# Writing the normalised rows of a two-block transformer on ACT in place of DVE

### What is the reference?

```python
def _layernorm(x, axis=-1, eps=1e-05):
    m = jnp.mean(x, axis=axis, keepdims=True)
    v = jnp.var(x, axis=axis, keepdims=True)
    return (x - m) / jnp.sqrt(v + eps)
...
    x = x + jnp.tanh(g_xattn[0]) * _L0_xattn_ref(_layernorm(x, axis=-1), ctx_1024, ...)
    x = x + jnp.tanh(g_ffn[0]) * _L0_ffn_ref(_layernorm(x, axis=-1), ...)
    x = x + jnp.tanh(g_xattn[1]) * _L1_xattn_ref(_layernorm(x, axis=-1), ctx_1024, mask_Bx1x1xS2_bf1, ...)
    x = x + jnp.tanh(g_ffn[1]) * _L1_ffn_ref(_layernorm(x, axis=-1), ...)
```

### What does the change do?

`norm_rows` moves from DVE's queue to ACT's. ACT computes `rstd*x + shift0` as an activation with scale and bias by partition, so `norm_scale` gets one more small instruction on DVE, `shift0 = -mean*rstd`, which counts the new semaphore `scaled`. ACT waits for it in front of each pair's rows. In the first block's loads the rows stand in front of the copies of the even chunk; in the first routing in front of `route_exp`; in the projections behind `blanked` and in front of the copy of the even chunk; in the second attention's loop behind `route_exp` at step 14 of a pair, where DVE had them.

```diff
+        shift0 = sb("shift0", [P, NT])
...
+            def norm_rows(n, t, slot, done):
+                act.wait_ge(scaled, n)
+                for s in range(t.stop - t.start):
+                    T = t.start + s
+                    ins = a.activation(XN[:, slot + s, :], X[:, T, 0:D], ACT.Identity, bias=shift0[:, T:T + 1],
+                                       scale=rstd[:, T:T + 1])
+                    if s % CT_TILES == CT_TILES - 1:
+                        ins.then_inc(done, 1)
+
             def load(c):
+                if c % 2 == 0:
+                    norm_rows(c // 2 + 1, pair(c // 2), pair(c // 2).start, xn_done)
                 act.wait_ge(xt_ps, c + 1)
...
                 elif step == "choose":
+                    norm_rows(NP + m + 1, pair(m), pair(m).start, rt[0]["xn"])
                     route_exp(0, m)
...
                     blanked(qmask[:, 1, :, :, :], q_blank)
+                if c % 2 == 0:
+                    norm_rows(2 * NP + c // 2 + 1, pair(c // 2), pair(c // 2).start, xn3)
                 act.wait_ge(x3t_ps, c + 1)
...
                     route_exp(1, k)
+                    norm_rows(3 * NP + k + 1, pair(k), slots(1, 2 * k).start, rt[1]["xn"])
...
-            def norm_rows(t, slot, done):
-                for s in range(t.stop - t.start):
-                    T = t.start + s
-                    ins = v_.tensor_scalar(XN[:, slot + s, :], X[:, T, 0:D], mv[:, T, 0:1], rstd[:, T:T + 1],
-                                           ALU.subtract, ALU.mult)
-                    if s % CT_TILES == CT_TILES - 1:
-                        ins.then_inc(done, 1)
-
-            def norm(t, slot, done):
+                v_.scalar_tensor_tensor(out=shift0[:, t], in0=mv[:, t, 0], scalar=-1.0, in1=rstd[:, t],
+                                        op0=ALU.mult, op1=ALU.mult).then_inc(scaled, 1)
+
+            def norm(t):
                 norm_scale(t)
                 tt(std[:, t], nwt[:, 0, 0:t.stop - t.start], rstd[:, t], ALU.mult)
-                norm_rows(t, slot, done)
...
-            def route_rows_normed(l, p):
-                if l == 1 and p >= 2:
-                    dve.wait_ge(pack_hi, NC + 2 * (p - 1))
-                norm_rows(pair(p), slots(l, 2 * p).start, rt[l]["xn"])
```

More of the change, by code:

```diff
@@ L262, in build @@
         fold_ps = sem("fold_ps")
-        xn_done = sem("xn_done")
+        xn_done, scaled = sem("xn_done"), sem("scaled")
         xt_ps, xt_done = sem("xt_ps"), sem("xt_done")
@@ L1238, in load @@
                 dve.wait_ge(x_in[c + 1], 32)
-                norm(pair(c // 2), pair(c // 2).start, xn_done)
+                norm(pair(c // 2))
                 if c == 0:
@@ L1477, in _ @@
                     route_choose(0, m)
-                    route_rows_normed(0, m)
                 elif step == "rows":
@@ L1568, in _ @@
                 dve.wait_ge(x_ff[0], 2 * p + 2)
-                norm(pair(p), pair(p).start, xn3)
+                norm(pair(p))
                 if p >= 1:
@@ L1624, in _ @@
                     route_choose(1, k)
-                k = pair_at(g, 14)
-                if k is not None:
-                    route_rows_normed(1, k)
                 k = pair_at(g, 15)
```

### What does the profiler show before the change?

The page is one execution under the profiler, slowest core; times in us unless marked ns, Lnnn a source line. Parts: engine busy times, 40 slices in busy tenths (PEclk is TensorE's granted clock), DMA queues, the critical chain, the costliest instruction groups (busy, mean ns, idle before and its releaser), DMA issues.

```text
span 929.0 us, 16361 instructions
## 1 busy us (share of the span) xinstructions
PE 536.5 (58%) x4815; PEld 435.1 (47%) x4816; DVE 456.7 (49%) x1518; ACT 280.1 (30%) x444; POOL 391.3 (42%) x438
## 2 busy tenths in 40 slices
PE   2588774323079899880456467464544102999970
PEld 2256563110068788770234356354433001888970
DVE  5673696643023233327662468778775620222224
ACT  1220011211034334333651277364554100322220
POOL 5111126656025565555000145165575562465660
PEclk9686876655589999995565578677565555999995
DMA  8999999123222222213224445233113112222218
GB/s 207 251 167 186 179 162 159 43 79 116 79 64 70 67 68 70 67 42 102 78 81 157 119 119 146 67 84 80 35 42 109 47 46 63 76 76 74 71 48 274
DMA packets 108272, 94.45 MB, mean 102 GB/s; under 512 B 11904, under 2 KB 96640, under 8 KB 108144
## 3 DMA queue, kind: packets, MB, share of 16 engines
q1 hardware_dynamic: 94144, 69.93, 34.8%
q0 software_dynamic: 9840, 21.60, 7.8%
q10 hardware_dynamic: 4224, 2.10, 0.8%
HBM read 46.15 MB, written 47.45 MB: 101 GB/s over the span
## 4 chain that ended last, share of the span: by engine, by line
PE 30%; DVE 24%; issue 14%; DMA 7%; another core or an unknown queue 7%; POOL 7%; ACT 5%; SPq 4%; DVEq 1%; ACTq 0%; POOLq 0%
PE PS L693 27%; POOL ys L471 4%; DVE work L1192 3%; DMA work<-ys 2%; DVE XN L1215 2%; DVE stats L1197 2%; DVE rtmp L1192 2%; POOL xs L460 2%; DMA k_parts<-work 1%; DVE X L1192 1%; DVE work L1598 1%; ACT work L1105 1%; DVE nwt L1204 1%; SPq L607 1%
## 5 line engine op out<-in xcount | busy, mean ns | idle before, releaser
L693 PE MATMUL PS<-work 128*128 128x36 f16 (+6 forms) x1376 | 108.5, 258 | 93.7 <-DVE work L1192 70.7
L471 POOL DMA_INDIRECT ys<-work x144 | 141.1, 980 | 34.0 <-issue 34.0
L693 PE MATMUL PS<-w,work 128*128 x1152 | 144.4, 278 | 14.2 <-issue 5.4
L693 PEld LDWEIGHTS PS<-w,work 128*128 128x128 f32 x1152 | 134.2, 192 | 24.0 <-issue 22.6
L693 PEld LDWEIGHTS PS<-work 128*128 128x128 f16 (+3 forms) x1376 | 86.7, 137 | 117.9 <-issue 83.2
L499 POOL TENSOR_TENSOR work<-XN,work 128x1024 f16<-128x1024 f32 x32 | 68.1, 2127 | 164.6 <-ACT work L1136 164.3
L1192 DVE TENSOR_TENSOR work<-PS,work 128x128 f32<-128x128 f32 (+4 forms) x130 | 51.1, 415 | 171.3 <-issue 69.4
L460 POOL DMA_INDIRECT xs<-pack,adr_i x96 | 94.6, 986 | 66.7 <-ACT pack L1039 36.6
L693 PE MATMUL PS<-work,w1h 128*128 128x256 f16 x576 | 102.0, 278 | 7.0 <-DVE work L1503 5.3
L1089 ACT ACTIVATE work<-PS,b 128x256 f32<-128x256 f32 x160 | 62.7, 477 | 107.5 <-PE PS L693 97.6
L693 PE MATMUL PS<-work,w1l 128*128 128x256 f16 x288 | 79.9, 277 | 0.0
(11 more groups left out here) (238 smaller groups left out, 867.2 us busy)
## 6 DMA issues: line engine op xcount, KB each, us to landing
xs<-zrow SPq DMA_DIRECT2D x8, 2210.0 KB
work<-xs SPq DMA_DIRECT2D x144, 65.0 KB
work<-ys SPq DMA_DIRECT2D x16, 512.0 KB, 4.6
k_parts<-work SPq DMA_DIRECT2D x24, 128.0 KB
q_parts<-w1l SPq DMA_DIRECT2D x24, 128.0 KB
w<-k_parts SPq DMA_DIRECT2D x8, 384.0 KB
work<-q_parts SPq DMA_DIRECT2D x8, 384.0 KB
work<-k_parts SPq DMA_DIRECT2D x32, 96.0 KB
```

The lines of the kernel that those rows point to most:

```text
L471: g.indirect_dma_start(ys[l], bass.IndirectOffsetOnAxis(xin[:, q, u, :].bitcast(U32)[:, D:D + 1], 0), yrow[:, q, u, :], None).then_inc(ff[ ...
L693: return t.matmul(o, lhsT, rhs, start=start, stop=stop, skip_group_check=True)
```

### How fast was the old version?

| | |
|---|---|
| median of 3 runs | 935.39 us (932.39 to 935.43) |
| the profiled execution | 930.76 us, span 929.0 us |
| busy in the span | PE 536.5 us (58%), DVE 456.7 us (49%), POOL 391.3 us (42%), ACT 280.1 us (30%) |
| chain that ended last, by engine | PE 30%, DVE 24%, issue 14%, DMA 7%, POOL 7%, ACT 5% |
| normalised rows on DVE (L1215) | 128 instructions, median 343 ns |
| busy from 110 us on: 100 to 140 us | DVE 31.92 of 40 us, ACT 4.68 of 40 us |
| busy in 440 to 500 us (three stretches of 20 us) | DVE 12.47, 14.81, 7.24 us; ACT 9.53, 13.64, 6.23 us |
| busy in 580 to 620 us | DVE 30.92 of 40 us, ACT 18.75 of 40 us |

### What did the forecast say?

The prediction priced the rows by their place in each engine's queue, with DVE bounding some stretches and ACT delaying the projections: 9 + 2 - 7 = +4 us, taken as +3 us after absorption, 938.5 us, range 930 to 946 us.

### Did it help?

New time over old: 1.0085, so slower.

| | before | after |
|---|---|---|
| median of 15 runs each | 937.23 us (931.48 to 944.28) | 946.15 us (938.51 to 949.99) |
| ratio | | 1.0085, 95% interval 1.0058 to 1.0112 |
| the profiled execution | 930.76 us, span 929.0 us | 945.73 us, span 944.0 us |

The kernel is 0.85% slower, 8.0 us by the ratio; the medians lie 8.9 us apart.

What follows compares the result with a forecast made beforehand.

Steps and rivals of the forecast that it cites:

- 7 us come back where DVE bounds the kernel: First routing and second attention: about 8 us of DVE's rows leave the chain of waits, 7 us counted as gained.
- the projections cost 8 to 9 us, three times near 3 us: Projections before the second attention: ACT's rows and PE's transposes delay third, fifth and seventh chunk near 3 us each, 8 to 9 us.
- ACT's row: All four places: a row on ACT with two operands of its own takes 0.3 us, eight take 2.4 us.
- 2 us in the loads: First block's loads: the fourth pair waits behind ACT's copy of pooled rows, each pair pays a handover; 2 us lost.
- some delay absorbed: After the projections: the loads of the queries that follow absorb some delay, so +4 us is taken as +3 us.

### Why the prediction came out as it did

Forecast were 938.5 us (+3 us) within 930 to 946 us, and slower by over 0.5% at 0.36, behind 0.47 for no such change. Measured were 946.15 us, just above the range, and a ratio of 1.0085: slower by over 0.5%. The kernel before took 937.23 us beside it, more than the 935.39 us from which the forecast started; on that base the ratio makes 943.3 us. The direction was right, the forecast size less than half of what it was.

**The main cause.** The change made the kernel slower because of one of its four places: ahead of the projections between the first experts and the second attention, ACT writes a pair's eight rows between its blanking of a mask buffer (or its copy of the previous projection) and its copy of the transposed chunk, for which PE waits. With that place alone on ACT the kernel took 947.06 us against 936.35 us before, ratio 1.0115; with that place alone back on DVE it took 935.53 us, ratio 0.9984. With the same rows on the same engine, but written one chunk earlier where ACT waits for PE anyway, it took 936.18 us, ratio 1.0011. So it was not the extra work on ACT, but where in its queue it stood.

**Wrong: 7 us come back where DVE bounds the kernel.** This is the step that failed. The chain of waits showed the rows for 2.06 and 2.13 us in the first routing and for 1.88 us twice in the second attention, and nearly all of it was counted as time that leaves. With the 2 us counted for the loads, the three places beside the projections were to gain 5 us. With these three on ACT and the projections' rows on DVE the ratio was 0.9984 (0.9954 to 1.0014): 1.5 us gained, at most 4.3 us.

- In the first routing about 4 us had been counted. With the rows on ACT there alone the ratio was 0.9985 (0.9956 to 1.0015), which has 0 and 4 us inside. The stretch stayed at 150.9 us, amid the 149.2 to 152.2 us with DVE's rows. In the changed kernel DVE waits 3.84 us for PE in the first pair, where it had waited for nothing. With the routing's rows alone on ACT that is 1.25 us, and there a lead of about 1 us in the first pair is gone by the third; what takes it up is open.
- In the second attention's loop 3.8 us had been counted. With the rows on ACT there alone the kernel took 933.04 us against 936.35 us, ratio 0.9961: 3.7 us, with 1.5 to 5.9 us in the interval. The stretch shortened by 2.6 to 3.6 us only. That the total matched is in part luck. Each of the first two pairs kept 1.5 us of 2.2 us, because the exponential now stands behind the rows in ACT's queue, GpSimd starts 0.73 us later, and a DVE multiply on the chain is held by that much longer (1.78 us in place of 1.05 us). And the chain of the kernel before held the rows for another 2.06 and 2.11 us in the third and fourth pair (at 697.80 and 729.44 us), which the forecast did not list; they gave next to nothing.

**Right: the projections cost 8 to 9 us, three times near 3 us.** Three delays make 3.1, 3.1 and 2.7 us (copy of the third, fifth and seventh chunk), and the first chunk adds 0.8 us. From the first row to the first exponential of the attention it took 95.5 and 95.7 us, against 85.4 to 87.7 us with DVE's rows. The mechanism was other than forecast, and that the size agreed is partly luck: four rows and the transposes were to stand in series, with the other four rows in their shade. In fact the copy stands behind all eight rows in ACT's queue, and they run without a gap from blanking to copy; the transposes end 0.28 us before the copy starts. It was also forecast that PE had transposed the third chunk before the blanking began; PE's transposes at 458.83 us ended 0.33 us after the blanking's start, which changes nothing, as the blanking took 7.02 us.

**Undersized: ACT's row.** It was estimated at 0.3 us, 2.4 us for eight. It takes 0.485 us, and eight take 3.20 us, 0.39 us from start to start, where DVE had 2.13 us. The nearest row, 0.265 us for 64 partitions, had no operand by partition. The Trainium skill, on the page "ScalarE: Activation LUTs", section "What ACT_TABLE_LOAD costs", states 186 ns and 0.833 ns an element with immediate scale and bias, about 93 ns more for each pointer operand, and an overlap of about 93 ns back to back. By that a row of 128 elements with two pointers takes 479 ns and eight are spaced at 386 ns (an estimate from that page); the trace agrees, with 484 ns in the median and 0.39 us.

**Beside the forecast: PE's clock.** In the kernel before, the projection of the fourth chunk ran at the full clock, and eight of its matmuls took 1.03 us in place of 1.85 us. The windows of the kernel before (us, busy by engine, granted clock, DMA):

```profile
472.60:474.50 1.90, 1.89 (x11) 1.38 (x12) 0.00 (x0) 0.00 (x0) 0.00 (x0) 1.00 0.13 29
```

and of the kernel after, same chunk:

```profile
483.00:485.10 2.10, 2.10 (x9) 2.10 (x10) 0.00 (x0) 0.00 (x0) 0.00 (x0) 0.50 0.14 35
```

That is 2.4 against 1.2 GHz, and about 1.8 us of the 11.4 us between the two profiles in this stretch (62.3 and 73.7 us). Against the kernel without such a chunk (64.1 us) the stretch is 9.6 us longer, which the delays account for. Among four kernels with DVE's rows three had one such fast chunk (62.3 us) and one had none (64.1 us); the two with ACT's rows behind the blanking had none, and the one with ACT's rows a chunk earlier had one. Whether the change takes the fast chunk away, or these two executions missed it, is not settled.

**Roughly right: 2 us in the loads.** The loads end 1 to 4 us later in the kernels whose loads are on ACT (115.3 to 116.3 us against 112.1 to 114.2 us). In the total, with that place alone on ACT, the ratio was 0.9997 (0.9958 to 1.0035), which neither shows nor excludes it.

**Right in kind: some delay absorbed.** One us was taken off for this. From ACT's last copied projection to the first exponential it took 23.1 us before and 22.0 us after, so 1.1 us were absorbed between these two profiles. Three other kernels with DVE's rows took 23.6, 25.3 and 25.4 us, so the size is not settled.

Put together by the runs alone, the projections' 10.8 us and the other three places' -1.5 us give 9.3 us, against 8.0 us measured for the whole (interval 5.4 to 10.5 us). The prediction had +9 for the projections, -5 for the rest and -1 for what is absorbed.

### What carries over to other kernels?

When work moves to an idle engine, look at what stands right behind it in that engine's queue: an engine can idle for more than half of a stretch (ACT was busy 29.4 of 62.7 us in the projections before) and still be the one that is waited for, and eight small instructions between a long one and a copy cost their full length. Search that queue for a wait on another engine and put the moved work there, if its inputs are ready by then; here this alone turned +0.85% into +0.1%. Time that the chain gives to an engine does not all leave with the work, and the chain has to be read to its end: of 7.9 us of rows on it in the second attention's loop less than half came back by the length of the stretch, and of 4.2 us in the first routing none that the stretch shows.

### What did the runs show of the hardware?

A DVE instruction can be held for the whole of a GpSimd one. In the timeline of the kernel after, GpSimd reads SBUF for 2.13 us, and a DVE multiply that starts 0.04 us later lasts as long:

```profile
603.97 2.13 POOL L500 TENSOR_TENSOR work<-XN,work 128x1024 f16<-128x1024 f32 x1 [5.96 <-ACT work L1151]
604.01 2.17 DVE L1208 TENSOR_TENSOR rtmp<-rtmp,rev 128x64 f32<-128x64 f32 x1
...
606.47 0.23 DVE L1208 TENSOR_TENSOR oh<-rtmp,rmax 128x64 f32<-128x64 f32 x1
```

DVE's multiply at 604.01 us ends 0.08 us after GpSimd, and another instruction of the same shape takes 0.23 us once GpSimd is done.

The multiply `rtmp<-oh,rtmp` (128x128) shows how much depends on the start. In the loop of the eight profiled kernels, wherever it started within GpSimd's 2.1 us it ended 0.15 or 0.16 us after GpSimd: 1.05 us long when it started 1.2 us in, 1.78 us long at 0.50 us in, and 1.98 us long at 0.29 us in. Where it started 0.11 us ahead of GpSimd, in the second pair of the kernel with the projections' rows back on DVE, it took 0.28 us:

```profile
666.72 0.28 DVE L1206 TENSOR_TENSOR rtmp<-oh,rtmp 128x128 f32<-128x128 f32 x1
666.83 2.16 POOL L500 TENSOR_TENSOR work<-XN,work 128x1024 f16<-128x1024 f32 x1 [3.94 <-ACT work L1149]
```

That step of the loop took 8.92 us, where with ACT's rows and the held multiply it took 9.5 us in the other kernels. So most of the 0.7 us that the loop gave back goes with the hold, as far as one such case shows. The Trainium skill, page "SBUF — State Buffer", section "Who interferes with whom", says that a DVE instruction with two inputs in SBUF contends with a GpSimd one that reads SBUF, and that the order of issue decides who blocks; the trace agrees in these cases. So a gain on DVE in this loop depends also on when GpSimd's subtraction starts, and that hangs on ACT's exponential.
